# A routed SwiGLU as 21 gathered tiles of (token, choice) rows instead of every expert for every token

**Profile.** One profiled execution on the slowest core, in us unless ns is written; L12 is line 12 of the kernel. 1 busy time (PEld: TensorE's weight loads), 2 busy tenths in 40 slices (PEclk: granted clock), 3 DMA queues, 4 the chain that ended last, 5 costly groups with the idle time before them and its releaser, 6 DMA issues. The chain is left out here.

```text
span 3561.6 us, 47051 instructions
## 1 busy us (share of the span) xinstructions
PE 3119.4 (88%) x15544; PEld 2341.2 (66%) x15544; DVE 2114.2 (59%) x3047; ACT 1276.6 (36%) x2118; POOL 1270.9 (36%) x935
## 2 busy tenths in 40 slices
PE   6899989989988988869977667999999999999868
PEld 4549546753864574569953336888888888888765
DVE  5756776677566652255558445765666566675451
ACT  3232323323332321122212234554545555455320
POOL 2304221431333040044206245655555555564110
PEclk9899999989999998979988889999999999999979
DMA  1250043015102507711025321212222122121110
GB/s 39 57 168 1 25 128 98 20 39 151 43 25 75 151 3 285 286 68 39 35 72 153 99 108 61 67 59 74 71 66 73 59 68 73 59 78 56 36 37 11
DMA packets 260167, 277.49 MB, mean 78 GB/s; under 512 B 83504, under 2 KB 209920, under 8 KB 255856
## 3 DMA queue, kind: packets, MB, share of 16 engines
q1 hardware_dynamic: 206192, 199.09, 17.7%
q10 hardware_dynamic: 53760, 75.52, 6.5%
HBM read 208.63 MB, written 65.93 MB: 77 GB/s over the span
## 5 line engine op out<-in xcount | busy, mean ns | idle before, releaser
L2129 POOL TENSOR_TENSOR gx_krms_sb<-gx_kmean_sb,minus_half_sb 125x4 f32<-125x4 f32 x192 | 193.7, 1009 | 482.5 <-DVE gx_kmean_sb L2176 482.5
L2020 PE MATMUL gx_ps_s<-gx_khalf_sb,gx_qhalf_sb 128*112 128x500 f32 x1152 | 292.3, 398 | 34.6 <-issue 23.4
L2050 PE MATMUL gx_ps_o<-gx_pT_sb,gx_val_sb 125*128 125x224 f32 x1536 | 317.4, 357 | 0.0
L1997 PE MATMUL gx_ps_k<-ga_wk_sb,ga_piece_sb 128*125 128x512 f32 x1152 | 298.9, 408 | 6.6 <-PEq L1687 6.6
L2190 DVE TENSOR_REDUCE gx_negmax_sb<-gx_ps_s 112x1 f32<-112x1500 f32 x128 | 220.2, 1721 | 124.3 <-PE gx_ps_s L2020 124.2
L2050 PEld LDWEIGHTS gx_ps_o<-gx_pT_sb,gx_val_sb 125*128 125x128 f32 x1536 | 283.5, 192 | 0.5
L472 PE MATMUL gv_psv<-gv_wv_sb,gv_vraw_sb 128*128 128x512 f32 x576 | 262.4, 605 | 12.0 <-ACT gv_vstage_sb L480 11.9
L2174 DVE TENSOR_REDUCE gx_kssq_sb<-gx_ksq_sb 125x4 f32<-125x512 f32 x192 | 131.7, 686 | 234.3 <-ACT gx_ksq_sb L2085 234.3
L381 DVE SCALAR_TENSOR_TENSOR gp_conv_sb<-gp_raw_sb,gp_w_sb,gp_conv_sb 128x896 f32<-128x896 f32 x192 | 240.5, 1258 | 38.4 <-ACT gp_conv_sb L369 33.9
L2020 PEld LDWEIGHTS gx_ps_s<-gx_khalf_sb,gx_qhalf_sb 128*112 128x112 f32 x1152 | 201.6, 177 | 88.7 <-issue 23.4
L303 PE MATMUL gp_proj<-xnT_sb,gp_w_sb 128*128 128x448 f32 x512 | 223.1, 582 | 34.6 <-DMA gp_w_sb<-gdn_w 27.7
(11 more groups left out here) (292 smaller groups left out, 6005.3 us busy)
## 6 DMA issues: line engine op xcount, KB each, us to landing
gx_val_sb<-values_hbm SPq DMA_DIRECT2D x64, 768.0 KB, 5.1
values_hbm<-gv_vstage_sb ACTq DMA_DIRECT2D x144, 256.0 KB, 2.4
ca_kv_sb<-c_ctx SPq DMA_DIRECT2D x16, 1536.0 KB, 10.7
ca_kvT_sb<-c_ctxT SPq DMA_DIRECT2D x16, 1500.0 KB, 14.7
ga_raw_sb<-x_ctxT SPq DMA_DIRECT2D x48, 500.0 KB, 5.7
gv_vraw_sb<-c_ctxT ACTq DMA_DIRECT2D x72, 256.0 KB, 3.2
rs_raw_sb<-s_w SPq DMA_DIRECT2D x8, 1536.0 KB, 6.2
values_hbm<-fm_vstage_sb ACTq DMA_DIRECT2D x36, 256.0 KB, 2.6
```

What stands on the lines that cost most here:

```text
L1997: last = nc.tensor.matmul(ps_k[0:KT, tile % 2, :], piece[:, slot, a, c, lo:lo + KT], wk[:, b, c, :], start=((c, a, b) == terms[0]), stop=( ...
L2020: last = nc.tensor.matmul(ps_s[0:PT, b, 0:KS], qhalf[:, j, of_q, 2 * h:2 * h + 2, :], khalf[:, h // 2 % 2, of_k, b * KS:(b + 1) * KS], sta ...
L2050: last = nc.tensor.matmul(ps_o[:, 0, 0:2 * PT], val[0:KT, h // 2 % 2, x, :], pT[:, x], start=(x == 0), stop=(x == NKT - 1))
L2129: nc.gpsimd.tensor_tensor(krms[:, tile % 2], kmean[:, tile % 2], k.minus_half[0:KT, 0:4], ALU.pow)\
```

**Starting point.**

- median of 3 runs: 3564.43 us (3564.12 to 3572.05)
- the profiled execution's own time: 3563.88 us
- its span in the profile: 3561.6 us
- mean granted TensorE clock: 0.937
- TensorE busy (PE), share of the span: 3119.4 us, 88%
- TensorE weight loads (PEld): 2341.2 us, 66%
- VectorE (DVE): 2114.2 us, 59%
- ScalarE (ACT): 1276.6 us, 36%
- GpSimd (POOL): 1270.9 us, 36%
- DMA: 277.49 MB, mean 78 GB/s

**Task.**

```python
# x + ffn(layernorm(x)); E = 8 experts, K = 2, D = 256, F = 512, float32
x = hidden_states.reshape(-1, d)
logits = x @ gate_w.T
probs = jax.nn.softmax(logits.astype(jnp.float32), axis=-1)
top_w, top_e = jax.lax.top_k(probs, K)
top_w = top_w / jnp.sum(top_w, axis=-1, keepdims=True)
w_full = jnp.zeros((T, E), x.dtype).at[rows, top_e].set(top_w)
y = jnp.zeros_like(x)
for e in range(E):
    h = jax.nn.silu(x @ w1[e].T) * (x @ w3[e].T)
    y = y + w_full[:, e:e + 1] * (h @ w2[e].T)
```

**Patch.** The (token, choice) pairs, 1792 of them, are sorted by expert into slots, each expert's group starting at a multiple of 128. However they fall, 21 tiles of 128 slots hold them. A new block counts the pairs of each expert with TensorE, finds each pair's slot and each tile's expert on VectorE, and scatters the normalised rows to a buffer in HBM with 16 indirect DMAs of GpSimd (8 groups of tokens, 2 choices); the buffer is cleared before that by a copy of zeros. The loop then takes tile by tile: a plain load of its 128 rows, two transposes, two up products, a SiLU and a product, one down product, and a plain store of the result to a second buffer. The weights of a tile (128 partitions x 12 KB) come by an indirect DMA whose row numbers were computed, into one of four slots. At the end 16 indirect DMAs gather the results to the tokens, and VectorE adds them to the residual with the weights of the choices. The products have plain float32 operands; the splits into high and low parts are gone, and with them the float32r type of this sublayer.

```diff
--- before.py
+++ after.py
@@ -52,6 +52,8 @@
+ECUTS = TOK // 128
+ETILES, WSLOTS = 2 * ECUTS + E0 - 1, 4
@@ -128,7 +130,7 @@
...
+def layernorm(nc, k, tag, loads, early=(), keep=None):
@@ -136,7 +138,7 @@
...
+        xn = keep if keep is not None else sb(nc, ctx, f"{tag}_xn", [PT, PAIRS, HID])
@@ -1143,7 +1145,7 @@
 def route(nc, k, tag, norm_tag, weight, bias, experts=8, loads=(), awaited=None,
...
+          pool_work=None, act_work=None, keep=None):
@@ -1166,7 +1168,7 @@
...
+        layernorm(nc, k, norm_tag, operands, keep=keep)
@@ -1244,153 +1246,252 @@
...
+def expert_slots(nc, k, t, s, plan):
+    CUTS, AT = plan[:, 128:128 + ECUTS], plan[:, 128 + ECUTS:128 + ECUTS + ETILES]
+    EARLIER = plan[:, 128 + ECUTS + ETILES:128 + ECUTS + ETILES + E0 * E0]
+    PART = plan[:, 128 + ECUTS + ETILES + E0 * E0:]
...
+        count = ps[:, 0, 0:(PAIRS + 1) * E0].rearrange("q (p e) -> q p e", e=E0)
...
+        @block.sync
+        def _(sp):
+            sp.wait_ge(s.cleared, 16)
+        @block.tensor
+        def _(pe):
+            pe.wait_ge(s.picked, 3)
+            nc.tensor.matmul(count, plan[0:PT, 0:128], picked[:], start=True, stop=False)
+            for p in range(PAIRS):
+                last = nc.tensor.matmul(count[:, p + 1:, :], k.ones[0:PT, :],
+                                        picked[:, p, :].unsqueeze(1).broadcast_to([PT, PAIRS - p, E0]),
+                                        start=False, stop=(p == PAIRS - 1))
+            last.then_inc(s.counted, 1)
         @block.vector
         def _(dve):
...
+            nc.vector.memset(picked[:, PAIRS, :], 0.0).then_inc(s.picked, 1)
+            nc.vector.tensor_scalar(picked[:, 0:PAIRS, :], k.rank[:], 1.5, None, ALU.is_lt).then_inc(s.picked, 2)
+            for m in range(2):
+                step(nc.vector.tensor_scalar(onehot[:, m], k.rank[:], float(m), None, ALU.is_equal))
...
+            step(nc.vector.tensor_tensor(weighed[:], onehot[:], k.prob[:].unsqueeze(1)
+                                         .broadcast_to([PT, 2, PAIRS, E0]), ALU.mult))
...
+            step(nc.vector.tensor_reduce(wraw[:], weighed[:], AX.X, ALU.add))
+            dve.wait_ge(s.counted, 1)
+            step(nc.vector.tensor_tensor(over[:], count[:, PAIRS, :].unsqueeze(2).broadcast_to([128, E0, ECUTS]),
+                                         CUTS.unsqueeze(1).broadcast_to([128, E0, ECUTS]), ALU.is_gt))
...
+            step(nc.vector.tensor_reduce(tiles[:], over[:], AX.X, ALU.add))
...
+            step(nc.vector.tensor_tensor(before[:], tiles[:].unsqueeze(1).broadcast_to([128, E0, E0]),
+                                         EARLIER.rearrange("q (e j) -> q e j", j=E0), ALU.mult))
...
+            step(nc.vector.tensor_reduce(first[:], before[:], AX.X, ALU.add))
...
+            step(nc.vector.scalar_tensor_tensor(out=place[:], in0=first[0:PT, :].unsqueeze(1)
+                                                .broadcast_to([PT, PAIRS, E0]), scalar=128.0,
+                                                in1=count[0:PT, 0:PAIRS, :], op0=ALU.mult, op1=ALU.add))
...
+            step(nc.vector.tensor_tensor(chosen[:], onehot[:], place[:].unsqueeze(1)
+                                         .broadcast_to([PT, 2, PAIRS, E0]), ALU.mult))
...
+            step(nc.vector.tensor_reduce(slotf[:], chosen[:], AX.X, ALU.add))
...
+            nc.vector.tensor_copy(k.slots[:], slotf[:]).then_inc(s.slots, 1)
+            step(nc.vector.tensor_tensor(end[:], first[:], tiles[:], ALU.add))
...
+            step(nc.vector.tensor_tensor(passed[:], end[:].unsqueeze(1).broadcast_to([128, ETILES, E0]),
+                                         AT.unsqueeze(2).broadcast_to([128, ETILES, E0]), ALU.is_lt))
...
+            step(nc.vector.tensor_reduce(expert[:], passed[:], AX.X, ALU.add))
...
+            step(nc.vector.tensor_scalar(rowf[:], expert[:], float(E0 - 1), 128.0, ALU.min, ALU.mult))
...
+            nc.vector.tensor_scalar(k.rows[:], rowf[:], PART, None, ALU.add).then_inc(s.rows, 1)
+            step(nc.vector.tensor_tensor(total[:], wraw[:, 0, :], wraw[:, 1, :], ALU.add))
...
+            step(nc.vector.reciprocal(rtotal[:], total[:]))
...
+            step(nc.vector.tensor_tensor(k.wchoice[:], wraw[:], rtotal[:].unsqueeze(1)
+                                         .broadcast_to([PT, 2, PAIRS]), ALU.mult))
...
+        @block.gpsimd
+        def _(pool):
+            pool.wait_ge(s.cleared, 16)
+            pool.wait_ge(s.slots, 1)
+            for m in range(2):
+                for p in range(PAIRS):
+                    nc.gpsimd.indirect_dma_start(k.slot_rows, bass.IndirectOffsetOnAxis(k.slots[:, m, p:p + 1], 0),
+                                                 k.xn[:, p, :], None).then_inc(s.scattered, 16)
+            pool.wait_ge(s.rows, 1)
+            for i in range(WSLOTS):
+                nc.gpsimd.indirect_dma_start(k.we[:, i, :], None, t["s_w"],
+                                             bass.IndirectOffsetOnAxis(k.rows[:, i:i + 1], 0)).then_inc(w_in[i], 16)
+            pool.wait_ge(s.scattered, 32 * PAIRS)
+def expert_tiles(nc, k, t, s):
...
+        xr = sb(nc, ctx, "et_xr", [128, 3, HID])
+        xT = sb(nc, ctx, "et_xT", [128, 2, CC, 128])
+        gate = sb(nc, ctx, "et_gate", [128, 2, FT * 128])
+        hid = sb(nc, ctx, "et_hid", [128, 2, FT, 128])
+        res = sb(nc, ctx, "et_res", [128, 2, HID])
+        got = sb(nc, ctx, "et_got", [PT, PAIRS, 2, HID])
+        up = pb(nc, ctx, "et_up", 4)
...
         @block.sync
         def _(sp):
...
+            def load(i):
+                if i >= 3:
+                    sp.wait_ge(s.turned, i - 2)
+                sp.dma_start(xr[:, i % 3, :], k.slot_rows[i * 128:(i + 1) * 128]).then_inc(x_in[i % 3], 16)
+            for i in range(3):
+                load(i)
+            for i in range(ETILES):
+                if i + 3 < ETILES:
+                    load(i + 3)
+                sp.wait_ge(s.evicted, i + 1)
+                sp.dma_start(k.result_rows[i * 128:(i + 1) * 128], res[:, i % 2, :]).then_inc(s.res_out[i % 2], 16)
         @block.tensor
         def _(pe):
...
+            for n in range(ETILES + 2):
+                i = n
+                if i < ETILES:
+                    pe.wait_ge(x_in[i % 3], 16 * (i // 3) + 16)
+                    if i >= 2:
+                        pe.wait_ge(s.xT, i - 1)
+                    for c in range(CC):
+                        last = nc.tensor.transpose(pt[:, i % 2, c * 128:(c + 1) * 128],
+                                                   xr[:, i % 3, c * 128:(c + 1) * 128], k.ident[:])
+                    last.then_inc(s.turned, 1)
+                i = n - 1
+                if 0 <= i < ETILES:
+                    pe.wait_ge(s.xT, i + 1)
+                    pe.wait_ge(w_in[i % WSLOTS], 16 * (i // WSLOTS) + 16)
+                    if i >= 2:
+                        pe.wait_ge(s.hidden, i - 1)
+                    for m in range(2):
+                        for f in range(FT):
+                            for c in range(CC):
+                                last = nc.tensor.matmul(up[:, i % 2 * 2 + m, f * 128:(f + 1) * 128],
+                                                        w13[i % WSLOTS][m][:, c, f * 128:(f + 1) * 128],
+                                                        xT[:, i % 2, c, :], start=(c == 0), stop=(c == CC - 1))
...
+                i = n - 2
+                if 0 <= i < ETILES:
+                    pe.wait_ge(s.hidden, i + 1)
+                    if i >= 2:
+                        pe.wait_ge(s.evicted, i - 1)
+                    for f in range(FT):
+                        last = nc.tensor.matmul(down[:, i % 2, 0:HID], hid[:, i % 2, f, :], w2[i % WSLOTS][:, f, :],
+                                                start=(f == 0), stop=(f == FT - 1))
+                    last.then_inc(s.downed, 1)
         @block.scalar
         def _(act):
...
+            for n in range(ETILES + 1):
+                i = n
+                if i < ETILES:
+                    act.wait_ge(s.upped, 2 * i + 1)
+                    if i >= 2:
+                        act.wait_ge(s.hidden, i - 1)
+                    nc.scalar.activation(gate[:, i % 2, :], up[:, i % 2 * 2, :], ACT.Silu).then_inc(s.gated, 1)
+                i = n - 1
+                if 0 <= i < ETILES:
+                    act.wait_ge(s.downed, i + 1)
+                    if i >= 2:
+                        act.wait_ge(s.res_out[i % 2], 16 * (i // 2))
+                    nc.scalar.copy(res[:, i % 2, :], down[:, i % 2, 0:HID]).then_inc(s.evicted, 1)
         @block.vector
         def _(dve):
...
+            for n in range(ETILES + 1):
+                i = n
+                if i < ETILES:
+                    dve.wait_ge(s.turned, i + 1)
+                    if i >= 2:
+                        dve.wait_ge(s.upped, 2 * (i - 1))
+                    nc.vector.tensor_copy(flat(xT[:, i % 2]), pt[:, i % 2, 0:HID]).then_inc(s.xT, 1)
+                i = n - 1
```

(154 more changed lines are left out.)

9 lines of the change are left out of this document (2 added, 7 removed).

**After the run.** The edit saved 1.4% of the run time.

The kernel after the change took 3516.64 us, the median of four runs (3502.38 to 3523.42), where the kernel before took 3564.55 us, also the median of four: a ratio of 0.9855, with a 95% interval of 0.9821 to 0.989. That is 47.9 us less. The profiled execution has a span of 3521.6 us, 40.0 us under the one before.

A forecast was written before the change was run, and what follows sets the result against it. TensorE bounds the expert loop (254 us) and should narrowly stay the bound. 141 + 7 + 20 + 9 + 20 + 6 - 5 = 198 us for 254, so 56 us less: 3508 us, between 3470 and 3585.

The forecast's parts named there:

- the first weights and rows: Ahead of the tile loop: fetching the first tile's weights and rows was to add 9 us.
- the loop: 21 tiles in place of the expert loop: 141 us, with TensorE narrowly the bound and weights fetched ahead into four slots.
- layernorm and routing: Start of the changed sublayer: about 5 us of routing was to be taken away.
- weights of the choices before, slots after: Before the tile loop: choosing slots was to add about 7 us of small VectorE steps and counting products.
- 16 scatters: Indirect scatters before the tile loop: put at 20 us, between 38 us in sequence and a few overlapped.
- last store, 16 gathers, last landing: Behind the tile loop: 20 us for the indirect gathers, 6 us for the last tile's store and the last landing.
- Sixteen indirect transfers: Scatters before and gathers behind the tile loop: 20 us each side, with no row that prices an indirect transfer.
- Routing: Before the slots: about 5 us less, from GpSimd splits beside a 3.10 us step and an exponential behind 2.84 us of casts.
- A tile: One pass of the tile loop on TensorE: 5.8 to 7.6 us, say 6.7, for up products, down product and two transposes.
- The strongest rival: Tile loop: indirect weight gathers take 10 us a tile, the loop 210 us, the whole 3577 us; slower had chance 0.25.
- The clear of the row buffer: Before the scatters: clearing the row buffer should end under the routing; no time of its own in the sum.

**Why the prediction was right, with two fifths of the gain from another cause.**

The forecast was 3508 us, 56 us less than before, all of it from the changed sublayer. The kernel took 3516.64 us, 47.9 us less. The total was near; its make-up was not, and that it came so near is luck: the changed sublayer gave 28 us less than forecast, and another, which the forecast left out, gave 20. **Of the gain, about 27 us come from the tiles, and about 20 us from a later sublayer, the grouped attention, whose TensorE loop the longer program moved to another place in memory.** With the kernel before unchanged but for 30 idle TensorE instructions ahead of that loop, the whole took 22.8 us less (3540.69 against 3563.44 us) and the grouped attention 1368.4 us instead of 1388.8; with 226 such instructions in the kernel after, the grouped attention took 1395.5 us and the gain shrank to 27.3 us (95% interval 17 to 35). These two runs show the cause: the 16 KB instruction fetches in that sublayer were 67 in the kernel before and 22 with its code moved, 23 in the kernel after and 67 with its code moved back. TensorE's waits without a cause in the profile, ahead of the attention's score products, were 23.4 us in the kernel before and 5.8 us with its code moved. No step of the forecast looked outside the changed sublayer; that is the step that was missing.

Inside the changed sublayer the direction was right and the size off by a factor of two: 27.7 us where 56 were forecast. Two terms account for it, the first weights and rows (14 us too low) and the loop (16.5 us too low). The length of the sublayer, by the steps of the sum (us, from the first instruction of its layernorm to that of the next sublayer):

| step | before | forecast | after |
|---|---|---|---|
| layernorm and routing | 30.6 | 5 less | 23.7 |
| weights of the choices before, slots after | 3.5 | 7 | 8.3 |
| 16 scatters | - | 20 | 20.2 |
| first weights and rows | - | 9 | 23.0 |
| loop | 254.5 | 141 | 157.5 |
| last store, 16 gathers, last landing | - | 26 | 24.8 |
| to the next sublayer's first instruction | 2.6 | - | 6.0 |
| sum | 291.2 | 56 less | 263.5 |

- *Sixteen indirect transfers were put at 20 us a side, without a row that priced one.* Measured: 20.2 us for the scatters, about as forecast; each occupies GpSimd for 0.94 us with 0.30 us to the next, and their transfers, which land 2.5 us after their issue, hide behind the issues. The gathers, with the last store ahead of them and the last landing behind, took 24.8 us where 26 were forecast.
- *Routing was to gain about 5 us.* It gained 6.9: the exponential no longer stands behind 2.84 us of casts, and the step on 64 columns takes 0.23 us with no GpSimd split beside it; before, it took 3.10 us (1536.31 to 1539.41) beside a split of 4.50 us that ended at 1539.3.
- *The first weights and rows were put at 9 us; they took 23.0.* The four weight gathers were issued in the block before the loop. The loop's block began only when their 6 MB had landed (the last gather 14.8 us after its issue, the first row load 15.9 us after it), although the only wait written at the end of the earlier block was for the scatters, which land about 2.5 us after their issue. With the gathers issued behind the block's end the loop's first product came 62.7 us into the sublayer instead of 75.2, and the whole took 3502.12 us.
- *A tile was put at 6.7 us of TensorE time, the middle of two prices for its 32 up products (3.7 us at 0.9 ns a column, 5.5 us at 0.17 us a record), and the loop at 141 us with TensorE as its bound.* The price by columns was the right one: the up products of an undisturbed tile took 3.74 us, and such tiles follow one another every 5.5 us. Yet the loop took 157.5 us, and TensorE was not its bound: it was busy for 132.2 us of it. The rows of a tile were loaded half a microsecond after a weight gather of 1.5 MB was issued, and landed 7.2 us later (the median) where the first three loads, with no gather beside them, landed in 2.0 to 2.4 us; a load three tiles ahead, issued only once an earlier tile's result had been evicted, had 4.7 us. TensorE waited nine times, 25.3 us in all, and after seven of these waits it ran for a while at a granted clock of 0.50, so that the up products of that tile took 4.90 to 6.42 us instead of 3.74 (mean granted clock 0.90 over the loop). With rows loaded six tiles ahead the loop took 119.0 us at a mean clock of 0.98, TensorE was busy for 118.2 us of it, and the whole took 3475.99 us; with rows three tiles ahead the loop took 148.3, 153.4 and 157.5 us in three traces. So of the 38.5 us that the late rows cost in the kernel after, about 25 are waits and 14 are products at the lower clock. The forecast of 141 us was near only because a price 22 us too high for the loop stood against a stall that it did not have: it checked that weights come ahead in time and did not ask it of the 128 KB of rows.
- *The strongest rival, weight gathers of 10 us a tile, did not come about.* They landed in 7.7 us (the median) and were issued two tiles ahead of their use, 10.8 us at the undisturbed pace, and TensorE never waited for one inside the loop of the kernel after.
- *The clear of the row buffer was to end under the routing.* It did: it landed 11.2 us after its issue at 1536.3 us, and the first scatter came at 1555.7.

Why the rows came late beside a gather was not tried by itself. The trace shows how they went: from 1614 to 1617 us 98 packets of SyncE's queue, nearly all of 1 KB, went beside 94 of the gather's, nearly all of 12 KB, and a row load and the gather ahead of it landed almost together (7.2 us for 128 KB, 7.6 us for 1.5 MB issued 0.5 us earlier).

What is open: which places of the grouped attention's loop are good, and why. Counted in the compiled programs, the loop has 1753 TensorE instructions of 64 bytes, 112 KB, or 6.85 pieces of 16 KB; it begins 36 instructions past a multiple of 256 in the program before and 66 past one after. The two runs with moved code show that these two places differ: the one moves the loop of the kernel before by 30 instructions to the place of the kernel after, with 22 fetches, the other moves that of the kernel after by 226 to the place of before, with 67. The places between them weren't tried, nor was it shown where in memory a piece begins. From the loop's second pass on there are nine fetches in every pass in the one place, more than the 6.85 pieces that the loop has, and none in the other. An estimate from the counts alone does not tell which place is the good one: if a piece began at every 256th instruction of the program, the loop would lie in seven pieces in the bad place and in eight in the good one, the wrong way round if fewer pieces were better. So the runs show that the place decides, and the reason is open.

**What to carry to other kernels.**

Compare the length of every stage before and after, also of those that a change does not touch: a long loop (here 1753 TensorE instructions, six passes) gained 20 us because code ahead of it grew, and lost them again when it was moved back, so a change should also be timed with such a loop held in place. When a loop's operands come through several queues, ask for each of them, the small ones too, when its load is issued and what large transfer is issued just ahead of it; here 128 KB of rows, and not 1.5 MB of weights, cost the loop 38 us of 157. Prefetches by GpSimd belonged behind the end of a block here: issued ahead of it, they held up the next block, which began 1.1 us after they had landed; behind it, the loop's first product came 12.5 us sooner.

**What the hardware showed beyond that.**

- Instruction fetch shows in the profile as packets of 16 KB on a queue of its own and as "issue" time of TensorE at instructions that have nothing to wait for: 17.6 us in 750 us for the grouped attention's loop in its bad place, none in its good one.
- The first instruction behind the end of a block came 15.9 us after GpSimd's last issue in it with four weight gathers in flight, and 4.4 us after it with scatters alone.
- The four weight gathers together moved 423 and 433 GB/s in the two stretches of 5 us from 1580 us on, against 266 GB/s over the fastest tile loop.
